# A two-layer transformer on one core: k-means table on GpSimd, centroids reordered, finishing stages merged and halved

## The edit

In `kmeans`, the centroids of the other half stand between the sum and the scan of the first assignment, instead of behind its comparison; TensorE makes the last sums of the old segment before its second assignment and the spread ahead of the third; ScalarE makes the terms one assignment earlier and half of the expansion ahead of the last `pair_odd`; and the four instructions of the table run on GpSimd. Beside that, `finish_heads` is taken into `attention`, in units of half a group in its last rounds; the search takes 15 steps of two bits with three trials each instead of 30 of one bit; the weights of layer 1 are loaded during the search; and what follows attention in layer 1 is one phase, `tail`, in two halves of the columns. Cut to its core (helpers of `tail` do what the old phases did, on 512 columns):

```diff
@@ -321,16 +321,15 @@
                 assign(hf, seg, 0)
                 if not first:
                     update(1 - hf, seg - 1, 2)
+                    update(1 - hf, seg - 1, 3)
                 assign(hf, seg, 1)
-                if not first:
-                    update(1 - hf, seg - 1, 3)
+                if not (first or final):
+                    spread(1 - hf, seg + 2)
                 assign(hf, seg, 2)
                 if final:
                     token_sums(0)
                 if not final:
                     update(hf, seg, 0)
-                if not (first or final):
-                    spread(1 - hf, seg + 2)
                 assign(hf, seg, 3)
                 if final:
                     token_sums(1)
@@ -350,11 +349,13 @@
 
         @block.vector
         def _(dve):
-            def assign(hf, seg, d):
+            def assign(hf, seg, d, between=None):
                 n = seg * DUOS + d
                 dist, pm = m["dist"], m["prefix"][:, d % 2]
                 dve.wait_ge(s["odd_ready"], n + 1)
                 nc.vector.tensor_tensor(dist[:], pairs_at(d)[:, :, 0:HC], m["pair_odd"][:, d % 2], ALU.add).then_inc(s["dist_sum"], 1)
+                if between is not None:
+                    centroids(*between)
                 dve.wait_ge(s["dist_sum"], n + 1)
                 nc.vector.tensor_tensor_scan(flat(pm), m["restart"][:], flat(dist[:]), 0.0, ALU.max, ALU.min).then_inc(s["prefix_ready"], 1)
                 dve.wait_ge(s["prefix_ready"], n + 1)
@@ -387,18 +388,6 @@
             def by_groups(u):
                 return nc.vector.tensor_tensor(by_group[:, u], cent[:, u, :].unsqueeze(1).broadcast_to([P, PER_LANE, CLUSTERS]),
                                                m["own_group"][:].unsqueeze(2).broadcast_to([P, PER_LANE, CLUSTERS]), ALU.mult)
-
-            def table(u, nth):
-
-                step = in_turn(dve, s["tab_step"], (nth - 1) * TAB_STEPS)
-                dve.wait_ge(s["terms_ready"], PER_LANE * nth)
-                term, two, words = m["term"], m["two"], m["words"]
-                step(nc.vector.tensor_tensor(two[:], term[:, 0:PER_LANE:2], term[:, 1:PER_LANE:2], ALU.add))
-                if not (isinstance(nth, int) and nth == 1):
-                    dve.wait_ge(s["table_ready"], QUADS * (nth - 1))
-                step(nc.vector.tensor_tensor(words[:, 0], two[:, 0], two[:, 1], ALU.add))
-                step(nc.vector.tensor_tensor(words[:, 1], words[:, 0], high_half(words[:, 0:1])[:, 0], ALU.subtract))
-                step(nc.vector.tensor_tensor(words[:, 2], words[:, 1], high_half(words[:, 1:2])[:, 0], ALU.subtract), s["parts_ready"])
 
             def one_hot(d):
                 dve.wait_ge(s["steps_ready"], (2 * KM_ITERS + 1) * DUOS + d + 1)
@@ -415,11 +404,7 @@
 
             def segment(hf, seg, first=False, final=False):
                 for d in range(DUOS):
-                    assign(hf, seg, d)
-                    if not (first or final) and d == 0:
-                        centroids(1 - hf, seg)
-                    if not (first or final) and d == 1:
-                        table(1 - hf, seg + 2)
+                    assign(hf, seg, d, between=(1 - hf, seg) if d == 0 and not (first or final) else None)
                     if final:
                         one_hot(d)
 
@@ -433,8 +418,6 @@
             by_groups(1).then_inc(s["first_set"], 1)
             dve.wait_ge(s["first_set"], 10)
             dve.sem_inc(s["cent_ready"], 2)
-            table(0, 1)
-            table(1, 2)
             segment(0, 0, first=True)
             with nc.vector.Fori(0, KM_ITERS) as it:
                 segment(1, it * 2 + 1)
@@ -453,15 +436,30 @@
                 pool.wait_ge(s["kept_sum"], KEPT_STEPS * (nth - 1) + 2)
                 nc.gpsimd.tensor_tensor(kept[:, 2], sd[:, 0], kept[:, 1], ALU.add).then_inc(s["kept_sum"], 1)
 
+            def table(nth):
+                step = in_turn(pool, s["tab_step"], (nth - 1) * TAB_STEPS)
+                pool.wait_ge(s["terms_ready"], PER_LANE * nth)
+                term, two, words = m["term"], m["two"], m["words"]
+                step(nc.gpsimd.tensor_tensor(two[:], term[:, 0:PER_LANE:2], term[:, 1:PER_LANE:2], ALU.add))
+                if not (isinstance(nth, int) and nth == 1):
+                    pool.wait_ge(s["table_ready"], QUADS * (nth - 1))
+                step(nc.gpsimd.tensor_tensor(words[:, 0], two[:, 0], two[:, 1], ALU.add))
+                step(nc.gpsimd.tensor_tensor(words[:, 1], words[:, 0], high_half(words[:, 0:1])[:, 0], ALU.subtract))
+                step(nc.gpsimd.tensor_tensor(words[:, 2], words[:, 1], high_half(words[:, 1:2])[:, 0], ALU.subtract), s["parts_ready"])
+
+            table(1)
+            table(2)
             with nc.gpsimd.Fori(0, KM_ITERS) as it:
                 keep(0, it * 2 + 1)
+                table(it * 2 + 3)
                 keep(1, it * 2 + 2)
+                table(it * 2 + 4)
 
         @block.scalar
         def _(act):
-            def expand(u, nth):
+            def expand(u, nth, some=range(QUADS)):
                 act.wait_ge(s["parts_ready"], nth)
-                for h in range(QUADS):
+                for h in some:
 
                     nc.scalar.activation(wt[:, u, :, h, :], high_half(m["words"][:]).rearrange("p a (l c) -> p (a l) c", l=LANES), ACT.Copy,
                                          scale=m["own_quad"][:, h:h + 1]).then_inc(s["table_ready"], 1)
@@ -476,15 +474,17 @@
 
             def segment(seg, u=None, nth=None):
                 for d in range(DUOS):
+                    if u is not None and d == DUOS - 2:
+                        terms(u, nth)
                     if u is not None and d == DUOS - 1:
-                        terms(u, nth)
+                        expand(u, nth, range(0, QUADS // 2))
                     n = seg * DUOS + d
                     act.wait_ge(s["pairs_ready"], n + 1)
                     if not (isinstance(seg, int) and seg == 0 and d < 2):
                         act.wait_ge(s["dist_sum"], n - 1)
                     nc.scalar.activation(m["pair_odd"][:, d % 2], pairs_at(d)[:, :, HC:2 * HC], ACT.Copy).then_inc(s["odd_ready"], 1)
                 if u is not None:
-                    expand(u, nth)
+                    expand(u, nth, range(QUADS // 2, QUADS))
 
             terms(0, 1)
             expand(0, 1)
...
+            def turn_unit(u):
+                g, c = divmod(u, HALVES)
+                heads, base = unit_at(u)
+                pe.wait_ge(s["out_read"], u + 1)
+                if u >= 2:
+                    pe.wait_ge(s["unit_done"], u - 1)
+                for t in range(TILES // 2):
+                    last = nc.tensor.transpose(heads[:, t * P:(t + 1) * P], osb[:, g, c * COLS + t * P:c * COLS + (t + 1) * P], m["ident"][:])
+                if masked:
+                    for t in range(TILES // 2):
+                        for part in range(3):
+                            last = nc.tensor.matmul(base[:, t, 0:QUADS * W], oht[:, g, c * COLS + t * P:c * COLS + (t + 1) * P], t3[:, g, part],
+                                                    start=(part == 0), stop=(part == 2))
+                last.then_inc(s["unit_turned"], 1)
+
+            def turn_joined(c):
+                pe.wait_ge(s["unit_done"], last_unit + c)
+                for t in range(TILES // 2):
+                    last = nc.tensor.transpose(joined_at(c, 0)[:, t * P:(t + 1) * P], y[:, c * TILES // 2 + t, :], m["ident"][:])
+                last.then_inc(s["y_turned"], 1)
+
+            def project_out(c):
+                pe.wait_ge(s["yT_ready"], c + 1)
+                nc.tensor.matmul(joined_at(c, 1), wo[:], yT[:, c * COLS:(c + 1) * COLS], start=True, stop=True).then_inc(s["out_ready"], 1)
...
+                if ROUNDS < r <= ROUNDS + last_unit:
+                    if r == ROUNDS + 1:
+                        pe.wait_ge(s["shifts_copied"], STEPS)
+                    turn_unit(r - ROUNDS - 1)
+                if r == ROUNDS + last_unit + 1:
+                    turn_joined(0)
+                if r == ROUNDS + last_unit + 2:
+                    project_out(0)
             values(ROUNDS - 1)
+            turn_unit(last_unit)
+            turn_joined(1)
+            project_out(1)
...
+            def join_unit(u):
+                g, c = divmod(u, HALVES)
+                heads, base = unit_at(u)
+                rden = m["rden"][:, 0:TILES // 2]
+                num = heads.rearrange("p (t h c) -> p t h c", t=TILES // 2, h=QUADS)
+                yg = y[:, c * TILES // 2:(c + 1) * TILES // 2].rearrange("p t (i g d) -> p t i g d", i=QUADS, g=QUADS)[:, :, :, g, :]
+                dve.wait_ge(s["unit_turned"], u + 1)
+                jstep(nc.vector.reciprocal(rden, num[:, :, :, DK]))
+                if masked:
+                    own = base[:, 0:TILES // 2, 0:QUADS * W].rearrange("p t (h c) -> p t h c", h=QUADS)
+                    jstep(nc.vector.tensor_tensor(rden, rden, own[:, :, :, DK], ALU.mult))
```

(251 more changed lines are left out.)

237 lines of the change are left out of this document (96 added, 141 removed).

## What the kernel has to compute

```python
def step(_, cent):                          # k-means, ten times, per batch and head
    dist = jnp.sum(jnp.abs(data[:, None, :] - cent[None, :, :]), axis=-1)
    lab = jnp.argmin(dist, axis=1)
    oh = (lab[:, None] == jnp.arange(n_clusters)[None, :]).astype(data.dtype)
    cnt = oh.sum(0)
    new = oh.T @ data / jnp.maximum(cnt, 1)[:, None]
    return jnp.where((cnt > 0)[:, None], new, cent)
...
x = _layernorm(x + _L0_attn_ref(...))       # clustered attention
x = _layernorm(x + _L0_ffn_ref(...))        # experts: the 512 best tokens of each expert
x = _layernorm(x + _L1_attn_ref(...))       # layer norm, attention, layer norm, dense 128-512-128
x = _layernorm(x + _L1_ffn_ref(...))        # channel mix: sigmoid(x Wr) * (relu(x Wk)^2 Wv)
```

## The kernel as it stood

| what | value |
|---|---|
| time, median of 3 (lowest to highest) | 4598.41 us (4584.79 to 4601.27) |
| profiled execution: time, span | 4594.55 us, 4592.8 us |
| mean granted TensorE clock | 0.811 |
| busy: PE, DVE, ACT, POOL | 3399.7, 3007.8, 1849.7, 84.1 us |
| k-means scan, L359, x352 | 349.1 us, 992 ns each |
| ScalarE copy `pair_odd`, L485, x352 | 176.9 us, 504 ns each |
| table on VectorE, L396 and L399 to L401, x88 each | 367, 263, 263 and 262 ns each |
| expansion `wt` on ScalarE, L466, x352 | 163.6 us, 540 ns each |
| VectorE in `finish_heads`, L959 to L976, busy and idle before | 121.7 us in eight calls |
| VectorE in the expert search, L1114 to L1120, busy and idle before | 83.7 us |

### Profiler output for the unedited kernel

How to read it: one execution, slowest core, us unless ns; L and a number is a source line. 1 busy time by engine, 2 the same in 40 slices (tenths; PEclk the granted TensorE clock), 3 DMA queues, 4 the chain that set the end, 5 groups by cost and what they waited for, 6 DMA issues and landing times. The chain is left out here.

```text
span 4592.8 us, 70181 instructions
## 1 busy us (share of the span) xinstructions
PE 3399.7 (74%) x26516; PEld 1757.7 (38%) x26516; DVE 3007.8 (65%) x4774; ACT 1849.7 (40%) x3500; POOL 84.1 (2%) x260
## 2 busy tenths in 40 slices
PE   5665986666976666976657963798779877978797
PEld 4553235552235552235543232323422342234223
DVE  5888856888847888737888733584367337723772
ACT  3331653331643332643332630175226423632462
POOL 0000000000000000000000000000000000000000
PEclk8786997776987786987886976798779887988797
DMA  1000001000100000100000101100010001000100
GB/s 44 0 0 30 22 10 33 0 0 30 31 6 28 0 3 28 31 6 28 0 17 14 31 1 37 48 22 1 5 49 22 1 5 49 22 0 6 59 11 5
DMA packets 70561, 83.96 MB, mean 18 GB/s; under 512 B 11344, under 2 KB 45648, under 8 KB 70352
## 3 DMA queue, kind: packets, MB, share of 16 engines
q1 hardware_dynamic: 63824, 73.36, 5.1%
q10 hardware_dynamic: 6528, 7.87, 0.5%
HBM read 45.35 MB, written 27.26 MB: 16 GB/s over the span
## 5 line engine op out<-in xcount | busy, mean ns | idle before, releaser
L287 PE MATMUL ps<-wt,ohp 128*128 128x100 bf16 x8448 | 607.7, 248 | 266.6 <-ACT wt L466 257.9
L797 DVE TENSOR_REDUCE shift_cols_again<-ps 128x1 bf16<-128x1024 f32 x512 | 607.6, 1223 | 199.5 <-PE ps L625 198.6
L797 DVE TENSOR_REDUCE shift_cols<-ps 128x1 bf16<-128x1024 f32 x512 | 607.3, 1223 | 159.5 <-PE ps L625 159.1
L790 ACT ACTIVATE probs<-ps 128x512 f32<-128x512 f32 x1024 | 544.9, 598 | 333.5 <-PE ps L645 331.6
L287 PEld LDWEIGHTS ps<-wt,ohp 128*128 128x128 bf16 x8448 | 556.9, 122 | 290.0 <-issue 243.6
L790 ACT ACTIVATE probs_again<-ps 128x512 f32<-128x512 f32 x1024 | 545.8, 598 | 302.8 <-PE ps L645 301.2
L625 PE MATMUL ps<-ka_again,qa_again 72*128 72x512 bf16 x1024 | 353.5, 432 | 92.6 <-DMA qa_again<-q_rows 77.0
L645 PE MATMUL ps<-qa_again,ka_again 73*128 73x512 bf16 x1024 | 358.2, 399 | 9.2 <-ACT probs_again L790 9.2
L645 PE MATMUL ps<-qa,ka 104*128 104x512 bf16 x1024 | 347.3, 387 | 20.4 <-DMA qa<-shift_rows 11.1
L485 ACT ACTIVATE pair_odd<-ps 128x400 f32<-128x400 f32 x352 | 176.9, 504 | 454.1 <-PE ps L287 452.6
L625 PE MATMUL ps<-ka,qa 103*128 103x512 bf16 x1024 | 341.6, 420 | 24.1 <-DVE shift_cols L797 21.6
(11 more groups left out here) (299 smaller groups left out, 3676.3 us busy)
## 6 DMA issues: line engine op xcount, KB each, us to landing
k_rows<-k_parts SPq DMA_DIRECT2D x12, 768.0 KB, 5.6
qa<-q_rows SPq DMA_DIRECT2D x128, 72.0 KB
ka<-k_rows SPq DMA_DIRECT2D x64, 144.0 KB
k_rows<-probs_again SPq DMA_DIRECT2D x36, 256.0 KB, 2.5
ka_again<-k_rows SPq DMA_DIRECT2D x64, 144.0 KB
qa_again<-q_rows ACTq DMA_DIRECT2D x64, 72.0 KB
qa_again<-q_rows SPq DMA_DIRECT2D x64, 72.0 KB
ka<-bias SPq DMA_DIRECT2D x64, 64.0 KB
```

Of the source, the lines that this page charges most:

```text
L287: last = nc.tensor.matmul(out[:, half, at:at + HQ], ohp[:, hf * LANES + 2 * a + u, st * P:(st + 1) * P], flat(wt[:, hf, part * LANES + 2 * ...
L790: nc.scalar.activation(probs[:, r % 2, i, :], scores_at(n), ACT.Exp, scale=SCALE).then_inc(s["exp_ready"], 1)
L797: nc.vector.tensor_reduce(m["shift_cols"][:, st % 2, 4 * i + t:4 * i + t + 1], at(("max", n)), AX.X, ALU.max, negate=True).then_inc(s["max ...
```

## A guess before measuring

It took the chain of waits to bind k-means, with larger terms elsewhere; k-means 25, tail 96, attention 30, search 30 and loads 20 us sum to 201 us, to 4397 us. Predicted 4400 us, range 4335 to 4465.

## Timing with the edit

Run time went down by 3.5%.

| | median (lowest to highest) | ratio to before, 95% interval |
|---|---|---|
| before | 4599.84 us (4584.79 to 4608.06) | |
| changed | 4436.78 us (4423.53 to 4448.84) | 0.9648 [0.9606, 0.9691] |

The account below looks back on a forecast made before the run.

Parts of the forecast that it names:

- K-means: In `kmeans`: the new order with the table on GpSimd gains net 0.3 us in each of 80 half-segments, 25 us.
- the chain of waits: In k-means: waits bind, not an engine; a half-segment lasts 14.0 us from one first `dist` to the next.
- the centroids come about 1.5 us earlier: In k-means: centroids moved ahead of the scan and comparison start about 1.5 us sooner, 145.56 becoming about 144.0.
- `pair_odd` between the two halves of the expansion: In k-means: `pair_odd` standing between the expansion's halves adds 0.5 us.
- the table on GpSimd: In k-means: the table takes about 2.0 us with gaps on GpSimd instead of 1.3 us on VectorE.
- worst case, 4820 us: In k-means: GpSimd's table delays expansion and `pair_odd` by 5 us per half-segment, 400 us, giving about 4820 us; slower 0.02.
- the 50 us: In k-means: shorter TensorE pauses, if they keep the granted clock up, bring perhaps 50 us more.
- Attention with its finish: Last attention rounds: joining units where VectorE idles saves about 7 us in eight attentions, less 3 us growth: 30 us.
- The rounds were to grow by 3 us per attention: Last attention rounds: the joined units lengthen them by 3 us, taken off the saving of about 7 us.
- The tail: Behind layer 1's last attention copy: overlapped halves shed 24 us per batch, 96 us in all.
- The search and the loads: Expert search: 15 heavier steps instead of 30 save 30 us; loads behind it save 20 us.

## Afterwards

### Why the prediction was right in the sum and wrong on k-means

The kernel went from 4599.84 to 4436.78 us (ratio 0.9648 [0.9606, 0.9691]), where 4400 us, 4335 to 4465, was forecast. **The main cause of the gain** is that work which had run in phases of its own now runs beside other work: finishing the heads inside the attention's last rounds (71.6 us come back when that alone is undone), the tail of layer 1 in two overlapped halves of the columns (68.6 us come back), and the shorter expert search with the weights loaded during it (117.4 to 60.7 us in the trace, 56.7 us; not undone on the chip). **The k-means part, which gives the change its name, lost 42.5 us**: with the old k-means put back and all else kept, the kernel took 4394.29 us.

*K-means, forecast 25 us faster (with a granted clock that might add 50 us), measured 42.5 us slower: the step failed.* It was right that the chain of waits binds and that the centroids come about 1.5 us earlier (measured 1.64 us in a segment of 14.07 us). It was right that `pair_odd` between the two halves of the expansion lengthens it (from 1.86 to 2.25 us, 0.39 us where 0.5 us was expected). The term that was mis-sized is the table on GpSimd: the prediction took four instructions at the length that they have on an idle GpSimd, about 2.0 us with gaps, and the trace shows 2.82 us against 1.26 us on VectorE. In its worst case, 4820 us, it did name a table that holds up the expansion and `pair_odd`, by 5 us per segment; the hold-up came, at 0.8 us more than the sum had. The steps of a segment add up: centroids 1.64 us shorter, spread 0.24 longer, table 1.56 longer, expansion 0.39 longer, gaps and the rest 0.06 shorter, which makes 14.57 us instead of 14.07. By this sum a table of 2.0 us would have left the segment some 0.3 us shorter than before, as forecast.

Alone, ahead of the loop of segments, the table's four instructions on GpSimd take 607, 394, 352 and 353 ns, very near the estimate of 560 and three times 370; inside the loop 761, 497, 362 and 965 ns. The excess comes from VectorE at the same moment. A subtraction of 128x100 takes 352 ns beside `dist`, VectorE's sum, which reads one operand from PSUM and one from SBUF, and up to 1143 ns beside the scan, which reads two from SBUF: in 77 of the 79 cases in which the last subtraction meets the scan it ends 143 to 149 ns behind the scan's end. What counts is which of the two began first: those 77 had begun during the scan or at most 6 ns ahead of it, the other two had begun 0.2 us ahead and took 352 ns, and so did the subtraction before it in all 55 cases in which a scan began while it ran. When VectorE was made to wait until the table stood, the last subtraction fell to 354 ns, the table to 2.06 us, and the kernel, with a wait more, to 4375.73 us.

The Trainium skill, "SBUF — State Buffer", section "Who interferes with whom", says that a VectorE instruction with two SBUF inputs contends with a GpSimd instruction that reads SBUF, and that one with at most one SBUF input outside the two-port modes does not. The trace agrees on both halves: 352 ns beside `dist`, 980 ns on average for the 77 subtractions that the scan held up.

The engine was the fault, not the order. With the new order and the table on VectorE the kernel took 4361.92 us, 75 us less than with the table on GpSimd; in the old order the same move cost 147 us (4394.29 to 4541.34 us). VectorE had no need of the relief: it was busy 1047 of the k-means stages' 1267 us before and 956 of 1312 us after, and the stages grew, since what a segment waits for is the chain. The windows view shows it, one row for a batch's k-means before and one after (us; busy PE, PEld, DVE, ACT, POOL; granted clock; DMA):

```profile
1397.60:1714.80 317.20, 203.59 (x3656) 181.46 (x3656) 261.80 (x600) 114.64 (x264) 14.63 (x60) 0.78 0.03 10
```

```profile
1405.20:1736.50 331.30, 221.86 (x3655) 201.42 (x3656) 238.60 (x511) 113.41 (x264) 70.05 (x148) 0.71 0.03 10
```

Nor did the 50 us come that shorter pauses of TensorE might have brought by a higher clock: the granted clock, 0.77 to 0.79 in the four k-means stages before, was 0.71 to 0.75 after. With the new order and the table on VectorE it was 0.78 in all four, so the order alone doesn't lower it. The spread's 0.24 us, about 20 us over 80 segments, for which the prediction had no term, don't follow that mean clock: at 0.78 the spread still took 1.56 us, in a segment of 13.40 us. Why it is longer in its new place was not tried.

*Attention with its finish, forecast 30 us, measured 71.0 us by the stages.* The mechanism was right: VectorE's idle time in the last rounds holds the joins. Two sizes were off. The rounds were to grow by 3 us per attention; from the last maximum to the last exponential it took 24.87 us before, and after 25.88 us in layer 0 and 24.87 us in layer 1, as a round of layer 1 is 2.06 us of ScalarE's exponentials and 0.50 us of their wait for scores, before and after, and the joins find room beside them. And the time from the last exponential to the stage's end fell from 18.7 to 8.2 us on average in layer 0 and from 15.4 to 7.1 us in layer 1, 8.4 to 10.6 us where about 7 us was expected. The stages of one execution are not exact to the microsecond: in six kernels with this same attention it took 2233.8 to 2257.6 us. But with attention and finish put apart again the time rose by 71.6 us.

*The tail, forecast 96 us, measured 68.0 us by the stages, 68.6 us when undone.* (With the tail put back in whole phases, the tail's own stage was 54.7 us longer in the one trace taken, and stages with unchanged code moved by up to 15.3 us.) The halves overlap during the dense network; behind it they hardly do. In the last batch 36.0 us pass from the end of the dense matmuls to the kernel's end (TensorE's granted clock 0.79). They hold the second half's sum and layer norm, the channel mix, the last layer norm and the store; the last three alone took 36.9 us before (granted clock 0.64). The timeline shows a first reason:

```profile
4410.17 1.02 PE L1333 MATMUL ps<-hid_again,fw 128*128 128x512 f32 x2
...
4413.41 0.75 DVE L1464 SCALAR_TENSOR_TENSOR xn<-xc,mu_k,y 128x512 f32<-128x512 f32 x1
4414.30 0.75 DVE L1453 SCALAR_TENSOR_TENSOR xa<-ps,fb,xa 128x512 f32<-128x512 f32 x1
4415.09 0.69 DVE L1454 TENSOR_TENSOR xc<-xc,xa 128x512 f32<-128x512 f32 x1
4415.89 2.07 PE L1307 MATMUL ps<-xc,center 128*128 128x512 f32 x2 [4.70 <-DVEq L71]
```

The second half's dense result stands at 4411.19, but VectorE, in order, first finishes the first half's mixing inputs and adds it at 4414.30, 3.1 us later, and so it does in all four batches: 12.4 us. TensorE idles 4.70 us meanwhile; its granted clock, 1.00 (2.4 GHz) in the 16 us before, is 0.50 (1.2 GHz) in the 8 us behind that idle time, and its next matmuls take 2.07 us where the same pair took 1.12 us earlier in this tail. Whether another order of VectorE's work would bring back the missing 28 us was not tried.

*The search and the loads, forecast 50 us, measured 56.7 us by the stages.* Half the steps mean half the waits for TensorE (22.1 to 11.1 us), and the loads' 22.1 us stage is gone.

So the 201 us that were forecast hold, by the stages, one part with the wrong sign (k-means, 69 us too good), one too large (the tail, 28 us) and two too small (attention, 41 us; search and loads, 7 us); with 6 us that the other stages lost this makes the 145.6 us between the two profiled executions, where the medians differ by 163 us. That the time fell within the range is in part luck: the misses partly cancel.

### What to carry to other kernels

Before moving instructions from VectorE to GpSimd, see which VectorE instructions will run beside them: those that read two operands from SBUF and had begun first held up GpSimd's here by up to 0.8 us each, and a table on the chain of waits went from 1.26 to 2.82 us although VectorE itself was relieved. Where a chain of waits sets a stage's time, as here, a less busy engine brings nothing; count the links, and put the quick engine on each. Finishing work that fitted into VectorE's idle rounds was nearly free (0 to 1.0 us of growth for 8 to 11 us saved), while of two halves on one in-order queue the later one started 3.1 us late, behind work of the first.

### What the runs showed of the hardware

Between GpSimd and a VectorE instruction that reads two operands from SBUF, the one that begins first keeps its time here, and the other is held up. Three rows of the changed kernel's timeline show it on two subtractions of one shape:

```profile
141.91 0.35 POOL L447 TENSOR_TENSOR words<-words 128x100 f32<-128x100 f32 x1
142.11 0.99 DVE L360 TENSOR_TENSOR_SCAN prefix<-restart,dist 128x400 f32<-128x400 f32 x1
142.34 0.91 POOL L448 TENSOR_TENSOR words<-words 128x100 f32<-128x100 f32 x1
```

The first runs when the scan begins and takes 0.35 us, as alone; the second begins during the scan and ends 0.15 us behind it.

The hold-up goes both ways. VectorE's comparison, 575 ns alone, took 828 ns on average in the 38 cases in which both the first two GpSimd sums of the table ran beside it; in the old order with the table on GpSimd, 60 scans beside the same two sums took 1303 ns instead of 992 ns. In these 60 cases the first sum had begun ahead of the scan and took 605 ns, as alone; the second began during the scan and took 957 ns instead of 394. So in a chain of short GpSimd instructions beside one long one of VectorE both sides lost, in turn. And a wait added to VectorE, which kept its comparison away from the table, made the kernel 61 us faster.
